# The last layer's context keys and values prepared in the first feed-forward instead of the opening, with all orders planned anew

## The chip, the cores and the metric

The kernel runs on the 8 cores of one Trainium2 chip, without any exchange between them. Each pair of cores has one of the 4 batches; each core of a pair computes half (256) of its 512 tokens to the end. The metric is the device time of the slowest core in microseconds, the median of several executions. An execution profiled on its slowest core gives the trace that is read here.

## What is computed

Four layers in sequence, on x (4 x 512 x 128, float32) and a context of 77 rows of width 128 per batch:

```python
x = L0(x, ctx)       # self-attention, cross-attention, gated feed-forward (sigmoid gate)
x = L1(x, ctx)       # self-attention, cross-attention, ReLU feed-forward, norms after each
x = L2(x, ctx)       # cross-attention and norm
x = L3(x, ctx)       # the last layer, with rounded operands:
#   sim  = fq(q, dq) @ fq(k, dk).T * scale,   out = fq(softmax(sim), dw) @ fq(v, dv)
#   fq(x, d) = (clip(round(x / d) + 128, 0, 255) - 128) * d
#   for the cross-attention of L3: k = ctx @ wk, v = ctx @ wv
```

All attentions have 16 heads of width 8. The k and v of each cross-attention hang on the context and a weight alone, so they can be made at any time before the cross-attention that reads them.

## The kernel before

A core keeps activations transposed (feature on the partition, token along the row) and works on its tokens in two streams of 256, s = 0 and 1. The attentions are called L0s, L0c, L1s, L1c, L2c, L3s and L3c (s for self, c for cross); the feed-forwards L0, L1 and L3.

The program has no loop order of its own. `plan()` lists every step with its engine, its duration from a table and what it comes after; `schedule()` is a list scheduler that walks forward in its own modelled time and, on each engine, takes among the steps that could start soonest the one with the largest weight (the longest chain of steps to the end) plus an entry of `LEAD`, a table of some 400 numbers keyed by step, attention and stream. What it decides is the order of each engine's instructions, the PSUM banks, the buffers, and how many filler products TensorE runs ahead of a step where the model sees it idle (L1138: a product of `mean_weights` with itself, whose result nobody reads). On the chip each engine runs its instructions strictly in this order and waits at semaphores.

`context_keys(start)` adds the steps for the context of the four cross-attentions. For L3c these are:
- `context_k` on TensorE (L1201), one product of 128x77;
- `context_integers` on VectorE (L1570, L1573, L1576: scale, clip, subtract; 128x77 each);
- `mask_k` on GpSimd (L1084), which spreads the rounded keys over 16 heads, 128x1232 in bf16;
- `context_v` on TensorE (L1194), one product of 77x128;
- `context_v` on VectorE (L1691 scale, L1694 clip, then L1698 four times, once for each group of heads).

For the other three, VectorE copies v (L1716, L1714), ScalarE copies k, and GpSimd builds blocks of keys (L1079, `context_blocks`). The table of durations has 0.6 us for `context_integers`, 0.3 us for a `context_v` on VectorE and 2.3 us for `mask_k`, and all context steps may start at 14.3 us of modelled time. The banks of `context_k` and `context_v` come from a ring of all eight (`dense()` returns "first" for them).

What is around them in the opening: the projections of L0s (L1177, L1185), their split in parts, the spreading of the parts in rows of terms (L1295, six products a step, evicted by ScalarE, L1455 and L1461), and the first scores of L0s (L1284). Each score fills a pair of banks; there are two such pairs, and VectorE's row maximum (L1722) has to read one before the next score may be written. In the same stretch VectorE sums the columns of the later output weights (L1622, L1624) for GpSimd to centre (L1069).

In the first feed-forward, TensorE computes the gate and linear products (L1232) and the down products (L1240); ScalarE applies the sigmoid (L1512), VectorE the two gatings (L1800, L1807). L0c's other stream is interleaved with it: GpSimd scales one of its outputs (L1091, `out_scale`), which the projections L1264 and L1251 read; L1780 and L1786 are that attention's sums and scaling on VectorE, and L1600 and L1604 the norm.

The masked keys are first read by L1390 and the rounded values by L1410, both in L3c, after 299 us.

Of the kernel before, what the change touches and what calls it, by code (L numbers as in the profile page):

```python
# [156 lines left out]
class Step:  # L157


    def __init__(self, engine, kind, args, takes, after, start):  # L160
# [25 lines left out]
LEAD = {('load', 2): -38.5, ('load', 3): 4.6, ('load', 4): -38.7, ('load', 5): 61.4, ('load', 7): 11.8,  # L186
        ('load', 8): -5.0, ('load', 9): -93.8, ('load', 10): 162.3, ('identity',): -193.6, ('center_vectors',): -3.3,
        ('vectors_centred',): 35.4, ('weight_mean', 'L1s'): 719.9, ('weight_centred', 'L1s'): 0.5,
# [171 lines left out]
def plan():  # L360
# [193 lines left out]

    def context_keys(start):

        for a in CROSS:
            x = add("tensor", "context_k", a, start=start)
            if a in QUANT:
                x = add("vector", "context_integers", a, after=[x])  # L560
# [1412 lines left out]
```

How the kernel before makes its waits and increments, by code:

```python
            @block.sync  # L1008
# [1 line left out]
                def load_weights(c):  # L1010
                    r = slice(*LOAD_COLS[c])
                    sp.dma_start(W[:, r], w_in[:, r]).then_inc(weights_loaded[c], 16)
                sp.dma_start(X[:, 0, :], x_in[:, 0, :]).then_inc(*mark("x_load0", 0, 16))
                sp.dma_start(center[:, :], center_in).then_inc(*mark("center_load", (), 16))
                sp.dma_start(V[:, :], v_in).then_inc(vectors_loaded, 16)
                sp.dma_start(head_of[:, :], head_in).then_inc(*mark("head_of_load", (), 16))
                sp.dma_start(X[:, 1, :], x_in[:, 1, :]).then_inc(*mark("x_load1", 1, 16))
                load_weights(0)
                sp.wait_ge(*at("select_cleared", ()))
                for g in range(GROUPS):
                    r = slice(32 * g, 32 * g + 32)
                    sp.dma_start(select[r, g, :, :, :, :], select_in[r, :, :, :, :]).then_inc(*mark(f"select_load{g}", (), 16))
# [4 lines left out]
                for kind, args in p.of("sync"):
                    if kind == "load":
                        load_weights(*args)
                    elif kind == "store":
                        u, src = args
                        r = slice(128 * u, 128 * u + 128)
                        sp.wait_ge(*at(*src))
                        sp.dma_start(out[:, r], X[:, 0, r]).then_inc(*mark(f"stored{u}", (), 16))
                for u in range(TILES):
                    sp.wait_ge(*at(f"stored{u}", ()))
```

## Time and profile before

| | us |
|---|---|
| median of 3 executions | 336.79 |
| the three | 364.01, 335.98, 336.79 |
| the profiled execution | 335.59 |
| its span on the slowest core (core 2) | 333.7 |
| spans of the eight cores | 331.7 to 333.7 |
| TensorE busy (fillers included) | 311.6 (93%) |
| VectorE busy | 257.6 (77%) |
| ScalarE busy | 237.7 (71%) |
| GpSimd busy | 67.4 (20%) |

The stages on the slowest core, from the trace: the opening until the first score at 17.3 us; L0s until about 66; L0c and the first feed-forward until about 124; L1s until about 171; L1c, the second feed-forward and L2c until about 249; L3s until about 302; L3c and the last feed-forward until 333.7.

The span is the time from the first to the last instruction of the slowest core; the execution's own time is 1.9 us longer. Busy shares are means over stages with different limits, so the value of an edit has to be read from the stage in which it lies. TensorE's share holds the fillers (45.8 us for the whole of L1138), which are idle time with another name.

### The profile page before, as it was taken

The numbers are of one execution on the slowest core, as the hardware profiler recorded it, in microseconds if no ns is written. First come the engines' busy times: TensorE is split into PE (matmuls) and PEld (weight loads), VectorE is DVE, ScalarE is ACT, GpSimd is POOL, SyncE is SP. The second block draws the span as 40 slices with busy tenths as digits, with TensorE's granted clock in tenths as the row PEclk, the third lists the DMA queues.
The fourth block names the chain that finished last, engine by engine and source line by source line (L and its number), as shares of the span: only waits on it lengthen the run. The fifth ranks groups of instructions, "written<-read, shape, count | busy, mean of one in ns | idle before, by whom it ended". The sixth has DMA issues, their size and how long they took to land.

```text
span 333.7 us, 7626 instructions; the slowest of 8 cores (331.7 to 333.7 us)
## 1 busy us (share of the span) xinstructions
PE 311.6 (93%) x2686; PEld 202.7 (61%) x2686; DVE 257.6 (77%) x516; ACT 237.7 (71%) x510; POOL 67.4 (20%) x113
## 2 busy tenths in 40 slices
PE   8969998999999999999999999999998899998696
PEld 8837433354766877643444656776667666566596
DVE  4798999988892777899979875349629899897753
ACT  2736877779459766878878647755972698988765
POOL 9168110000000000000000000000000466666320
PEclk9998999999999999999999999999999999999779
DMA  6980000000000000000000000000000000000000
GB/s 131 232 279 0 2 4 2 2 0 2 0 4 2 0 0 2 2 0 3 2 3 2 0 2 0 3 0 2 0 2 1 2 0 3 0 2 3 1 2 18
DMA packets 3252, 5.95 MB, mean 18 GB/s; under 512 B 784, under 2 KB 1936, under 8 KB 3216
## 3 DMA queue, kind: packets, MB, share of 16 engines
q1 hardware_dynamic: 3216, 5.46, 6.1%
q8 instruction: 24, 0.39, 0.5%
q14 instruction: 12, 0.10, 0.1%
HBM read 5.33 MB, written 0.13 MB: 16 GB/s over the span
## 4 chain that ended last, share of the span: by engine, by line
PE 70%; DVE 21%; ACT 4%; issue 4%; POOL 0%; ACTq 0%; DVEq 0%; POOLq 0%
PE banks L1333 11%; PE banks L1224 7%; PE banks L1295 6%; PE banks L1138 6%; PE banks L1317 6%; DVE neg_max L1722 5%; PE banks L1232 5%; PE banks L1211 4%; PE banks L1264 4%; PE banks L1284 4%; PE banks L1161 3%; PE banks L1170 2%; PE banks L1177 2%; PE banks L1358 2%; DVE L0s_terms L1736 2%
## 5 line engine op out<-in xcount | busy, mean ns | idle before, releaser
L1492 ACT ACTIVATE probs<-banks 128x512 f32<-128x512 f32 x128 | 70.3, 595 | 15.5 <-PE banks L1317 14.2
L1722 DVE TENSOR_REDUCE neg_max<-banks 128x2 f32<-128x1024 f32 x64 | 75.7, 1217 | 6.4 <-PE banks L1284 6.1
L1138 PE MATMUL banks<-mean_weights 128*128 128x128 f32 x270 | 45.8, 304 | 1.2 <-POOL complement L1045 1.2
L1091 POOL TENSOR_TENSOR hidden<-hidden,out_sums 128x256 f32<-128x256 f32 x10 | 7.3, 735 | 190.5 <-ACT out_sums L1505 190.5
L1138 PEld LDWEIGHTS banks<-mean_weights 128*128 128x128 f32 x270 | 39.5, 212 | 8.3 <-issue 5.5
L1333 PE MATMUL banks<-probs,v_ones 128*32 128x256 f32 x512 | 39.6, 390 | 0.1
L1533 ACT ACTIVATE probs<-banks,neg_max_scaled,quant_scalars 128x512 f32<-128x512 f32 x32 | 24.6, 776 | 6.2 <-POOL neg_max_scaled L1106 6.2
L1224 PE MATMUL banks<-identity,cross_scores 128*77 128x128 f32 x144 | 25.4, 281 | 0.1
L1295 PE MATMUL banks<-parts,term_rows 128*128 128x256 bf16 x192 | 25.4, 283 | 0.0
L1224 PEld LDWEIGHTS banks<-identity,cross_scores 128*77 128x77 f32 x144 | 17.7, 147 | 8.6 <-issue 3.8
L1113 POOL TENSOR_SCALAR probs<-probs,prob_reciprocals 128x512 f32<-128x512 f32 x32 | 21.7, 692 | 5.5 <-DVE prob_reciprocals L1827 4.8
L1647 DVE TENSOR_REDUCE neg_max<-banks 128x8 f32<-128x616 f32 x24 | 19.0, 793 | 4.9 <-PE banks L1211 4.7
L1295 PEld LDWEIGHTS banks<-parts,term_rows 128*128 128x128 bf16 x192 | 18.1, 101 | 5.6 <-issue 3.1
L1484 ACT ACTIVATE probs<-banks 77x512 f32<-77x512 f32 x32 | 17.8, 587 | 4.0 <-PE banks L1224 3.9
L1819 DVE TENSOR_REDUCE neg_max<-banks 128x2 f32<-128x1024 f32 x16 | 19.4, 1216 | 1.4 <-PE banks L1347 1.2
L1317 PE MATMUL banks<-L1s_terms 50*128 50x256 bf16 x128 | 19.5, 273 | 0.8 <-ACT probs L1492 0.7
L1358 PE MATMUL banks<-identity,probs 128*128 128x128 f32 x128 | 19.3, 278 | 0.8 <-DVE L0s_terms L1736 0.4
L1317 PE MATMUL banks<-L0s_terms 50*128 50x256 bf16 x128 | 19.2, 273 | 0.8 <-ACT probs L1492 0.3
L1333 PEld LDWEIGHTS banks<-probs,v_ones 128*32 128x32 f32 x512 | 10.8, 108 | 14.1 <-issue 12.3
L1211 PE MATMUL banks<-context_key_blocks,cross_queries 64*128 64x308 f32 x96 | 17.9, 457 | 1.3 <-DVE cross_scores L1649 1.1
L1600 DVE SCALAR_TENSOR_TENSOR normed<-banks,centred_vectors,rest 128x256 f32<-128x256 f32 (+1 forms) x16 | 7.2, 447 | 13.9 <-ACT rest L1437 13.9
L1477 ACT ACTIVATE cross_scores<-cross_scores 128x616 f32<-128x616 f32 x18 | 12.9, 718 | 6.4 <-DVE cross_scores L1649 6.3
(170 smaller groups left out, 626.2 us busy)
## 6 DMA issues: line engine op xcount, KB each, us to landing
weights<-weights_in SPq DMA_DIRECT2D x3, 512.0 KB, 10.5
weights<-weights_in SPq DMA_DIRECT2D x3, 256.0 KB, 9.7
weights<-weights_in SPq DMA_DIRECT2D x1, 704.0 KB, 7.8
weights<-weights_in SPq DMA_DIRECT2D x1, 448.0 KB, 10.3
weights<-weights_in SPq DMA_DIRECT2D x2, 192.0 KB, 7.6
term_rows<-term_rows_in SPq DMA_DIRECT2D x4, 96.0 KB, 3.6
weights<-weights_in SPq DMA_DIRECT2D x1, 320.0 KB, 10.9
x<-x_t SPq DMA_DIRECT2D x2, 128.0 KB, 2.5
```

Of the source, the lines that this page charges most:

```text
L1113: nc.gpsimd.tensor_scalar(r, r, qrec[:, u, PAIR * n + e:PAIR * n + e + 1], MAGIC, ALU.mult, ALU.add).then_inc(*mark("int_rounded", args))
L1138: nc.tensor.matmul(banks[:, place, 0:128], mean_w[:, :], mean_w[:, :], start=True, stop=True)
L1211: i = nc.tensor.matmul(banks[:, p.place[kind, args] + b, 0:CHUNK], XQ[r, s, 128 * u:128 * u + 128], k, start=True, stop=True)
L1224: i = nc.tensor.transpose(bank((kind, args))[0:CTX, S * j + 128 * u:S * j + 128 * u + 128], E[:, n:n + CTX], ident[:, :])
L1295: i = nc.tensor.matmul(bank((kind, args))[:, S * b:S * b + S], select[:, g, "qk".index(w), part, b, :].bitcast(BF16), parts[:, s, part if ...
L1317: i = nc.tensor.matmul(bank((kind, args))[:, S * b:S * b + S], terms(a, "k", h, ROWS)[:, 128 * kt:128 * kt + 128], terms(a, "q", h, ROWS)[ ...
L1333: i = nc.tensor.matmul(half(("pv_bank", (a, s, pair)))[VW * j:VW * j + VW, :], v_tile(a, kt)[:, GROUP * g + j, :], (head_probs(args, j) if ...
L1358: i = nc.tensor.transpose(bank((kind, args))[:, 128 * kt:128 * kt + 128], P[:, unit(u, n) % PROB_SLOTS, k:k + 128], ident[:, :])
L1492: nc.scalar.activation(P[:, p.place["probs", (a, s, g, kt)], SEQ * e:SEQ * e + SEQ], bank(("score_t", args)), ACT.Exp, scale=SCALE[a]).the ...
L1533: nc.scalar.activation(P[:, m % PROB_SLOTS, SEQ * e:SEQ * e + SEQ], banks[:, p.place["int_score", args[:3]] + e, :], ACT.Exp, scale=quant( ...
L1722: nc.vector.tensor_reduce(nmax[:, ATTENTIONS.index(a), s, u, h:h + PAIR], banks[:, place:place + PAIR, :], AX.X, ALU.max, negate=True).the ...
L1819: nc.vector.tensor_reduce(nmax[:, ATTENTIONS.index(a), 0, u, pair_heads(n)], banks[:, place:place + PAIR, :], AX.X, ALU.max, negate=True). ...
```

## The change

The steps of L3c's context get a later start in modelled time, 95 us in place of 14.3, and the whole `LEAD` table is replaced. The durations, the starts of all other steps, the rings of banks and the emitting code are the same; no instruction is added or dropped but for the fillers, whose number follows from the gaps in the plan.

```diff
@@ the table of leads, 131 lines replaced by 133 @@
-LEAD = {('load', 2): -38.5, ('load', 3): 4.6, ('load', 4): -38.7, ('load', 5): 61.4, ('load', 7): 11.8,
+LEAD = {('load', 2): 2.7, ('load', 3): -25.5, ('load', 4): 23.3, ('load', 5): 20.8, ('load', 7): -111.6,
...
-        ('context_v', 'L2c'): -35.5, ('context_k', 'L3c'): 406.8, ('context_integers', 'L3c'): -107.2,
-        ('mask_k', 'L3c'): -14.6, ('context_v', 'L3c'): 48.7, ('context_blocks', 'L0c'): -21.2,
+        ('context_v', 'L2c'): -9.4, ('context_k', 'L3c'): 62.4, ('mask_k', 'L3c'): 91.9, ('context_v', 'L3c'): 48.1,
...
@@ -320,6 +322,7 @@
 SHIFTED_TAKES = {"cross_max": 0.9, "cross_exp": 0.45, "cross_sum": 0.72}
+QUANT_CONTEXT = 95.0
 LOADS_FROM, LOADS_EACH = 14.0, 1.2
@@ -555,6 +558,7 @@
     def context_keys(start):

         for a in CROSS:
+            start = QUANT_CONTEXT if a in QUANT else start
             x = add("tensor", "context_k", a, start=start)
             if a in QUANT:
                 x = add("vector", "context_integers", a, after=[x])
```

`CROSS` is (L0c, L1c, L2c, L3c) and `QUANT` is (L3s, L3c), so that the new start holds for L3c alone.

## Rows read from the trace of the kernel before

**Rows 1.** Page, part 1: busy time, share of the span, instructions

```profile
PE 311.6 (93%) x2686; PEld 202.7 (61%) x2686; DVE 257.6 (77%) x516; ACT 237.7 (71%) x510; POOL 67.4 (20%) x113
```

**Rows 2.** Windows: stretch, its length, busy us (instructions) by engine, TensorE clock, DMA

```profile
17.29:22.30 5.01, 2.02 (x17) 1.21 (x17) 4.97 (x11) 1.25 (x2) 2.99 (x2) 1.00 0.95 331
22.30:50.00 27.70, 27.04 (x250) 14.00 (x254) 26.49 (x44) 19.57 (x36) 11.79 (x18) 0.94 0.06 21
...
100.00:125.00 25.00, 24.80 (x150) 18.92 (x148) 13.93 (x36) 19.23 (x38) 0.73 (x1) 1.00 0.00 1
```

**Rows 3.** Timeline of the opening: start, duration, engine, line, operation, idle before

```profile
15.93 0.30 DVE L1570 TENSOR_SCALAR context_k_rounded<-banks,quant_scalars 128x77 f32<-128x77 f32 x1 [0.32 <-PE banks L1201]
16.27 0.20 DVE L1573 TENSOR_SCALAR context_k_rounded<-context_k_rounded 128x77 f32<-128x77 f32 x1
...
16.50 0.20 DVE L1576 TENSOR_SCALAR context_integers<-context_k_rounded 128x77 bf16<-128x77 f32 x1
...
16.86 2.25 POOL L1084 TENSOR_TENSOR context_k_masked<-context_integers,head_of_row 128x1232 bf16<-128x1232 bf16 x1 [7.59 <-DVE context_integers L1576]
16.88 0.34 DVE L1691 TENSOR_SCALAR context_v_rounded<-banks,quant_scalars 77x128 f32<-77x128 f32 x1
...
17.25 1.93 DVE L1694 TENSOR_SCALAR context_v_rounded<-context_v_rounded 77x128 f32<-77x128 f32 x1
...
17.29 0.61 PE L1284 MATMUL banks<-L0s_terms 48*128 48x512 bf16 x4
...
17.83 1.48 PE L1295 MATMUL banks<-parts,term_rows 128*128 128x256 bf16 x12
...
19.07 1.22 POOL L1079 TENSOR_TENSOR context_key_blocks<-context_keys,head_of_row 128x616 f32<-128x616 f32 x1
19.22 1.35 DVE L1698 TENSOR_SCALAR v_integers<-context_v_rounded 77x32 bf16<-77x32 f32 x4
...
21.02 1.21 DVE L1722 TENSOR_REDUCE neg_max<-banks 128x2 f32<-128x1024 f32 x1
...
22.30 0.13 PEld L1284 LDWEIGHTS banks<-L0s_terms 48*128 48x128 bf16 x2 [3.26 <-DVE neg_max L1722]
```

**Rows 4.** Lines L1694 and L1698 alone: durations ns min/median/max

```profile
L1694 DVE TENSOR_SCALAR hidden<-hidden x2: 293/294/294, 254.6 to 258.8; 128x256 f32<-128x256 f32 x2
...
L1698 DVE TENSOR_SCALAR v_integers<-context_v_rounded x4: 166/167/1095, 19.2 to 20.4; 77x32 bf16<-77x32 f32 x4
```

**Rows 5.** Chain of work that ended last: start, us, what

```profile
15.71 0.20 PE banks L1201 x2
...
22.72 1.85 PE banks L1295 x12
...
25.11 2.33 PE banks L1295 x12
...
27.77 1.42 PE banks L1295 x12
```

**Rows 6.** Windows, finer: the clock after the opening and in the last layer

```profile
24.00:25.00 1.00, 1.00 (x5) 0.20 (x3) 1.00 (x2) 0.51 (x2) 1.00 (x2) 0.50 0.07 20
...
314.00:316.00 2.00, 1.80 (x15) 1.63 (x16) 0.69 (x4) 2.00 (x13) 1.51 (x4) 0.50 0.00 0
316.00:320.00 4.00, 4.00 (x24) 3.98 (x24) 2.06 (x7) 1.59 (x6) 2.90 (x5) 0.50 0.02 4
```

**Rows 7.** Timeline and windows at the start of the first feed-forward

```profile
106.86 0.73 POOL L1091 TENSOR_TENSOR hidden<-hidden,out_sums 128x256 f32<-128x256 f32 x1 [12.93 <-ACT out_sums L1505]
...
109.94 0.59 PE L1264 MATMUL banks<-hidden,centred_weights 128*128 128x256 f32 x2
...
100.00:104.00 4.00, 4.00 (x34) 3.27 (x36) 0.92 (x3) 3.69 (x9) 0.00 (x0) 1.00 0.00 0
104.00:108.00 4.00, 4.00 (x40) 2.42 (x36) 1.29 (x4) 3.75 (x7) 0.73 (x1) 1.00 0.02 4
```

**Rows 8.** Windows of L1138 (fillers) on TensorE: stretch, length, busy, clock

```profile
100.00:125.00 25.00, 1.99 (x12) 1.00 0.00 1
```

More of the change, by code:

```diff
@@ L185 @@
 CHOICE = 0.05
-LEAD = {('load', 2): -38.5, ('load', 3): 4.6, ('load', 4): -38.7, ('load', 5): 61.4, ('load', 7): 11.8,
-        ('load', 8): -5.0, ('load', 9): -93.8, ('load', 10): 162.3, ('identity',): -193.6, ('center_vectors',): -3.3,
-        ('vectors_centred',): 35.4, ('weight_mean', 'L1s'): 719.9, ('weight_centred', 'L1s'): 0.5,
[110 rows of a table removed]
-        ('down', 'L3', 0): 48.4, ('ff_add', 'L3', 0): -122.1, ('store', 0, ('x_add', ('L3', 0))): -66.5,
[10 rows of a table removed]
-        ('down', 'L3', 1): -229.5, ('ff_add', 'L3', 1): 196.5, ('store', 1, ('x_add', ('L3', 1))): 26.3}
+LEAD = {('load', 2): 2.7, ('load', 3): -25.5, ('load', 4): 23.3, ('load', 5): 20.8, ('load', 7): -111.6,
+        ('load', 8): -43.3, ('load', 9): -193.7, ('load', 10): 222.0, ('identity',): 138.9,
+        ('center_vectors',): -14.7, ('vectors_centred',): -15.2, ('weight_mean', 'L1s'): 100.6,
[112 rows of a table added]
+        ('ff_add', 'L3', 0): 117.7, ('store', 0, ('x_add', ('L3', 0))): 13.3, ('center', 'L3n2', 1): -187.7,
[10 rows of a table added]
+        ('store', 1, ('x_add', ('L3', 1))): 3.5}
 X_LOADED, WEIGHTS_LOADED, FIRST_LOADS_ISSUED = (4.9, 5.7), (6.0, 14.3), 5.5
```

239 rows, old and new, of the table LEAD are left out of this document.

## The prediction

> **What bounds the kernel now.** I read the busy time first [rows 1]: TensorE 93%, VectorE 77%. Neither settles anything, as TensorE's share holds fillers. The windows by stage say more [rows 2]. From 22.3 to 50 us (L0s) both are full, TensorE 27.04 and VectorE 26.49 of 27.70. From 100 to 125, where the moved work goes, TensorE has 24.80 of 25 and VectorE only 13.93. One stretch falls out of the pattern: 17.29 to 22.30. There VectorE is full (4.97 of 5.01) while TensorE works 2.02 and no filler runs. The timeline shows why [rows 3]. TensorE writes two scores at 17.29 (four products), spreads terms until 17.83 + 1.48 = 19.31, and then has nothing: its next score needs a pair of banks, the first row maximum L1722 starts only at 21.02, and the next score comes at 22.30 after 3.26 us of idle. VectorE in the meantime is at L3c's context. So the end is set there by VectorE's queue in front of the first row maximum, and everything behind it (VectorE's 32 row maxima of L0s, and all that follows) is moved by that.
>
> **What is taken out of the opening.** VectorE's instructions for L3c are L1570 0.30, L1573 0.20, L1576 0.20, L1691 0.34, L1694 1.93 and the four of L1698 1.35: 4.32 us [rows 3]. Two are far from their own price. L1694 took 1.93 us on 77x128, while on 128x256 it takes 0.294; the first L1698 took 1.095, its neighbours 0.167 [rows 4]. L1694 ended at 19.18, and GpSimd's mask L1084 at 16.86 + 2.25 = 19.11; the slow L1698 started at 19.22 and so ended at 20.31, with GpSimd's L1079 ending at 19.07 + 1.22 = 20.29 [rows 3]. Both were held until GpSimd was through, and some 1.7 + 0.9 = 2.6 us of the 4.32 are waiting of that kind.
>
> The Trainium skill, "SBUF — State Buffer", section "Who interferes with whom", gives the reason: VectorE in a mode that uses two ports and GpSimd take one shared port pair as an exclusive lock, and the later of the two stands still until the other's instruction ends. The trace agrees. By that rule the move does not cure the collision: the mask is released by the same three instructions behind which the clip L1694 stands, wherever they are put, so 2.6 us would be lost again in the feed-forward; by the rows alone it need not be lost. What that would cost here is the second case below.
>
> How much earlier does the first row maximum start? From VectorE's side: the copies of the other contexts stay (L1716 and L1714), so it could start at once when a score is there. From TensorE's side: the scores start at 17.29, less L3c's two products; a `context_k` step takes 0.20 on the path [rows 5], two such steps about 0.4, so 16.9; four products in 0.61 end at 17.5, the first two at about 17.2, and a hand-over as short as that from L1576 (ending 16.70) to L1084 (16.86) [rows 3] puts the row maximum at about 17.4 to 17.5 rather than 21.02: 3.5 us. But the third score then waits for TensorE itself, whose spread would end at 19.31 - 0.4 = 18.9 rather than letting it go at 22.30: 3.4 us. The ends are 3.0 (without the 0.4 us of products) and 4.3 (all of VectorE's removed time). I take **3.3 us**, near the lower bound as both engines meet there.
>
> Does it carry? TensorE's idle of 3.26 us is followed by a granted clock of 0.50, the 1.2 GHz level, at 24 to 25 us [rows 6], and twelve products of the spread took 1.85 and 2.33 there, against 1.42 at full clock [rows 5]. The idle goes, so the slow stretch should go too, which gives TensorE another 0.43 + 0.91 = 1.3 us over two such dozens. I count nothing for it: VectorE has no idle worth a word there (26.49 of 27.70) [rows 2] and is what the scores wait for. Zero to 1.3 us is the bound. VectorE's row maxima run back to back after that, so the 3.3 us arrive at L0c whole.
>
> **What is added to the feed-forward.** The new start is 95 us of modelled time, and the steps of L3c have only L3c's chain behind them, so that the planner takes them when nothing else is ready. TensorE: two products, about 0.4 us [rows 5], where it is full [rows 2] but for 12 fillers of 1.99 us [rows 8]; the cost is 0 if they take a filler's place, 0.4 if not. VectorE: 4.32 less the 2.6 of waiting is 1.7 us; between 100 and 108 us it works 0.92 + 1.29 = 2.2 of 8 [rows 7], so 5.8 us of idle cover even the full 4.32. Without that cover it would cost 1.7 to 4.3. GpSimd: the mask of 2.25 stands in the same queue as `out_scale`, L1091, at 106.86 to 107.59, whose product L1264 reads it at 109.94 [rows 7]: 2.3 us of slack against 2.25. A wait for L3c's products is in front of whatever VectorE has next (the gating of the feed-forward or L1604 of the norm), by at most one instruction held to 1.93 us. I take **0.5 us**; the bounds are 0 and 1.93 + 0.4 = 2.3.
>
> **The new orders.** All leads are new, and the instructions are the same, so what can change is where engines wait. No row shows it. The nearest price is in the last layer: from 314 to 320 us TensorE has 5.80 us of work at the 1.2 GHz level [rows 6], which at full clock would be 2.9. A better order there could give 2.9 back, a worse one could make another such stretch elsewhere. I take **0**, with 2.9 to either side. The planner has 0.3 us for a `context_v` on VectorE, where L3c's took 3.6 [rows 3]; with that step out of the opening, plan and chip agree better there, which is a reason that the new order should be carried out as planned.
>
> **The sum.** 335.6 (the profiled execution) - 3.3 + 0.5 + 0 = 332.8. The median of the three was 1.2 above the profiled execution, so 334.0 against 336.8, a gain of 0.8%.
>
> **The cases.**
> 1. The forecast: opening 3.3 us shorter, the added work nearly hidden. 334.0, by itself 332 to 335.5. Chance 0.50.
> 2. The collision comes back. L1694 and a L1698 are held by the mask again, and a gating or a norm that the feed-forward's products wait for stands behind them: 2.3 to 3.3 us given back, 336.0 + 0.3 = about 336.5. For it: the order of the steps is the same, so the hold is nearly sure; against: 5.8 us of VectorE's idle around it [rows 7]. Chance 0.16.
> 3. The new order also does better later, above all in the last layer, where the slow clock of 314 to 320 goes [rows 6]: 334.0 - 2.9 = 331.1, and with the 1.3 of the opening's clock 329.8. Chance 0.17.
> 4. The new order does worse in the last layer or in L3s by one such stretch: 334.0 + 2.9 = 336.9. Chance 0.09.
> 5. The other side, slower. The moved steps stop TensorE in the feed-forward as they did in the opening: VectorE spends all 4.32 us [rows 3] ahead of a gating, TensorE idles about 3 us and comes back at the low level, where two dozen spread products were 1.3 us dearer [rows 5]. Then 334.0 - 0.5 + 4.3 + 1.3 = 339.1. [...] Chance 0.08.
>
> That the steps land elsewhere is part of the cases: later than 125 us they would be in L1s beside row maxima, at 1.7 to 4.3 us of a full VectorE, which is case 2 or 5.
>
> **How the numbers follow.** The likeliest is case 1, 334.0. The range goes from 329.5 (case 3 nearly whole) to 338.5 (cases 2 and 4 whole, case 5 left out), and leaves out about 0.15. A difference of 2% (6.7 us, under 330.1 or over 343.5) is about what a measurement of this kernel can tell from no change. Below lies the outer half of case 3, 0.09; above only case 5 with another loss on top, 0.03; the rest is 0.88.
>
> **What would show it.** In the new trace the first L1722 should start at about 17.5, no idle of TensorE over 1 us should follow the first scores, and the clock from 23 to 27 us should be 1.00. L0s's last products and L0c's should come 3.3 us earlier. L1570 to L1698 for the context and L1084 should stand between 100 and 120, with L1694 over 1 us if the collision is back, and L1084 should not push L1091 so far that L1264 waits. TensorE's idle and fillers from 95 to 125 tell case 1 from 2 and 5. The clock from 300 us on tells 3 from 4. I am wrong in the main step if L1722 starts at 17.5 and L0c does not come about 3 us earlier, and in the sum if the stages after 125 us change their lengths by more than 2 us together.

## The result, and the profile after

| | before | after |
|---|---|---|
| median of 4 runs, us | 336.45 | 333.20 |
| ratio | | 0.9907 (0.9881 to 0.9932) |
| the profiled execution, us | 335.59 | 333.53 |
| spans of the eight cores, us | 331.7 to 333.7 | 328.8 to 330.8 |

A gain of 0.9%, with 0.8% forecast. Some executions, as the one of 364.01 us before, are 4 to 8% longer than the others, and the ratios leave them out. The lines of the kernel after are those of before plus four: L1722 is L1726 now, L1694 is L1698, L1698 is L1702, L1084 is L1088.

Page of the kernel after, part 1, and its windows on core 2 (columns as in [rows 2]):

```profile
PE 310.0 (94%) x2676; PEld 201.6 (61%) x2676; DVE 256.2 (77%) x516; ACT 237.9 (72%) x510; POOL 67.3 (20%) x113
...
17.00:22.00 5.00, 4.62 (x39) 3.08 (x38) 4.93 (x10) 2.84 (x5) 4.88 (x7) 1.00 0.95 316
22.00:50.00 28.00, 27.18 (x271) 13.45 (x269) 27.44 (x47) 21.23 (x41) 8.14 (x14) 1.00 0.06 22
100.00:125.00 25.00, 24.87 (x148) 19.29 (x145) 15.85 (x45) 19.22 (x37) 1.68 (x2) 1.00 0.01 2
...
314.00:316.00 2.00, 2.00 (x14) 1.98 (x14) 1.12 (x3) 0.33 (x1) 1.80 (x4) 0.50 0.03 8
316.00:320.00 4.00, 4.00 (x45) 3.77 (x44) 1.59 (x5) 3.79 (x8) 0.24 (x1) 0.93 0.00 0
```

In the opening (17 to 22 us) TensorE works 4.62 of 5.00 us where it had 2.02 of 5.01 [rows 2], and the clock of L0s is 1.00 instead of 0.94. The busy sums of the page hardly moved, as the same instructions run.

The opening on core 2 of the kernel after, timeline:

```profile
16.16 2.58 POOL L1083 TENSOR_TENSOR context_key_blocks<-context_keys,head_of_row 128x616 f32<-128x616 f32 x2 [6.87 <-ACT context_keys L1473]
...
16.50 1.15 DVE L1642 TENSOR_TENSOR parts<-rest,parts 128x256 bf16<-128x256 f32 x1
...
17.80 0.81 PE L1299 MATMUL banks<-parts,term_rows 128*128 128x256 bf16 x6 [0.38 <-DVE parts L1642]
...
18.55 0.60 PE L1288 MATMUL banks<-L0s_terms 48*128 48x512 bf16 x4
...
19.19 4.72 DVE L1726 TENSOR_REDUCE neg_max<-banks 128x2 f32<-128x1024 f32 x4
```

TensorE's stop before the third score is gone, and the first row maxima run four in a row. The 3.26 us of [rows 3] are the idle time of the weight loads; between the products themselves it was 3.01 us. Core 2 before, timeline:

```profile
22.33 0.39 PE L1284 MATMUL banks<-L0s_terms 48*128 48x512 bf16 x2 [3.01 <-DVE neg_max L1722]
22.65 1.92 PE L1295 MATMUL banks<-parts,term_rows 128*128 128x256 bf16 x12
...
25.05 2.40 PE L1295 MATMUL banks<-parts,term_rows 128*128 128x256 bf16 x12
```

But in the kernel after the first row maximum is at 19.2 us, not at 17.5: the new order has a split and a spread in front of the first score, which stands at 18.55, where before it was at 17.29 [rows 3].

The moved steps on core 2 of the kernel after, timeline:

```profile
95.49 0.34 PE L1205 MATMUL banks<-context,weights 128*128 128x77 f32 x2
...
96.81 0.34 DVE L1695 TENSOR_SCALAR context_v_rounded<-banks,quant_scalars 77x128 f32<-77x128 f32 x1
...
97.18 0.22 DVE L1698 TENSOR_SCALAR context_v_rounded<-context_v_rounded 77x128 f32<-77x128 f32 x1
...
97.44 0.43 DVE L1702 TENSOR_SCALAR v_integers<-context_v_rounded 77x32 bf16<-77x32 f32 x4
...
98.35 0.20 DVE L1580 TENSOR_SCALAR context_integers<-context_k_rounded 128x77 bf16<-128x77 f32 x1
...
98.70 2.25 POOL L1088 TENSOR_TENSOR context_k_masked<-context_integers,head_of_row 128x1232 bf16<-128x1232 bf16 x1 [7.97 <-DVE context_integers L1580]
...
103.11 0.73 POOL L1095 TENSOR_TENSOR hidden<-hidden,out_sums 128x256 f32<-128x256 f32 x1 [2.16 <-ACT out_sums L1509]
```

They landed in L0c, some 5 us ahead of the feed-forward. VectorE does the values first and the keys last, so the mask is released when the clip is through: the clip takes 0.22 us (1.93 before) and the four of L1702 0.43 (1.35 before) [rows 3]. `mask_k` ends at 100.95, and L1095 waits for ScalarE, not for it.

Where the time went is read from all cores, as the first context product starts between 14.2 and 16.1 us, by core and execution. The table has means over the eight cores of start times in the timelines (us), for all the profiled kernels that the text below returns to:

```
kernel                         first  first    last   first     first  first  span
                               score  row max  score  up prod.  score  score
                               L0s    L0s      L0s    of FF     L1s    L3s
before                         17.1   20.8     72.6   105.6     128.1  258.2  332.9
after                          18.7   19.3     69.1   105.1     125.1  255.5  330.0
e1_moved_pinned                16.6   17.0     68.0   101.4     124.0  254.2  328.6
e2_keys_first                  17.1   17.5     68.5   101.9     124.4  254.6  328.9
e3_mask_later                  16.9   18.0     69.8   102.9     125.4  255.5  329.4
e4_leads_only                  19.4   23.2     74.8   108.7     139.8  280.1  354.6
e5_start_only                  17.8   18.7     70.6   105.1     129.0  259.0  333.7
e6_in_first_ff                 16.9   17.4     68.3   101.4     129.5  259.7  334.3
e7_after_blocks_later          18.3   19.0     69.2   105.2     125.2  255.6  330.1
e8_other_contexts              16.6   17.0     68.2   103.3     125.8  255.9  330.1
e9_fillers                     17.1   20.8     71.8   104.8     127.3  257.5  332.2
e10_scores_first               17.9   19.1     70.5   106.3     126.4  256.7  330.8
e11_scores_first_blocks_later  17.8   18.4     70.2   106.0     126.0  256.4  330.5
e12_in_l1s                     16.9   17.3     68.3   101.3     123.8  255.0  329.6
```

After against before: L0s is through 3.5 us earlier (72.6 - 69.1), where "through" means that its last score has started. (The bounds of stages given ahead of the prediction are rougher: on core 2 the last score of L0s starts at 72.8 us and the first of L1s at 128.4, not at about 66 and 124, since the two streams and the stages overlap.) From there to L1s it is 56.0 against 55.5, to L3s 130.4 against 130.1, to the end 74.5 against 74.7. So 2.9 us of span are left: 3.5 gained in the opening and L0s, 0.6 given back behind them.

### The profile page after: what moved, and what is told of

It is laid out like the page before. It is cut to its first block, busy times and chain, and to the rows that moved or that the text cites. A ratio compares the mean times of both kernels' runs of the same rounds, so it can differ in the third digit from the quotient of the medians.

```text
span 330.7 us, 7606 instructions; the slowest of 8 cores (328.8 to 330.8 us)
## 1 busy us (share of the span) xinstructions
PE 310.0 (94%) x2676; PEld 201.6 (61%) x2676; DVE 256.2 (77%) x516; ACT 237.9 (72%) x510; POOL 67.3 (20%) x113
## 4 chain that ended last, share of the span: by engine, by line
PE 62%; DVE 25%; ACT 6%; issue 5%; POOL 1%; ACTq 0%; DVEq 0%; POOLq 0%
PE banks L1337 10%; DVE neg_max L1726 8%; PE banks L1228 7%; PE banks L1142 6%; PE banks L1321 5%; PE banks L1236 4%; PE banks L1215 4%; PE banks L1268 4%; PE banks L1299 3%; PE banks L1288 3%; PE banks L1165 2%; PE banks L1181 2%; ACT probs L1496 2%; PE banks L1362 2%; DVE L0s_terms L1740 2%
## 5 line engine op out<-in xcount | busy, mean ns | idle before, releaser
L1726 DVE TENSOR_REDUCE neg_max<-banks 128x2 f32<-128x1024 f32 x64 | 75.4, 1217 | 5.7 <-PE banks L1288 5.6
L1142 PE MATMUL banks<-mean_weights 128*128 128x128 f32 x260 | 44.3, 304 | 1.2 <-POOL complement L1049 1.2
L1095 POOL TENSOR_TENSOR hidden<-hidden,out_sums 128x256 f32<-128x256 f32 x10 | 7.3, 727 | 179.6 <-ACT out_sums L1509 179.6
L1142 PEld LDWEIGHTS banks<-mean_weights 128*128 128x128 f32 x260 | 38.2, 211 | 8.6 <-issue 5.6
L1299 PE MATMUL banks<-parts,term_rows 128*128 128x256 bf16 x192 | 24.0, 273 | 0.4 <-DVE parts L1642 0.4
L1299 PEld LDWEIGHTS banks<-parts,term_rows 128*128 128x128 bf16 x192 | 17.5, 98 | 5.6 <-issue 3.6
L1321 PE MATMUL banks<-L1s_terms 50*128 50x256 bf16 x128 | 20.2, 272 | 0.6 <-ACT probs L1496 0.2
L1321 PE MATMUL banks<-L0s_terms 50*128 50x256 bf16 x128 | 19.5, 273 | 0.7 <-ACT probs L1496 0.4
L1362 PE MATMUL banks<-identity,probs 128*128 128x128 f32 x128 | 19.3, 278 | 0.8 <-DVE L0s_terms L1740 0.4
L1362 PEld LDWEIGHTS banks<-identity,probs 128*128 128x128 f32 x128 | 14.0, 141 | 4.4 <-ACT L0s_terms L1547 1.5
```

The costliest lines, as they stand in the source:

```text
L1142: nc.tensor.matmul(banks[:, place, 0:128], mean_w[:, :], mean_w[:, :], start=True, stop=True)
L1299: i = nc.tensor.matmul(bank((kind, args))[:, S * b:S * b + S], select[:, g, "qk".index(w), part, b, :].bitcast(BF16), parts[:, s, part if ...
L1321: i = nc.tensor.matmul(bank((kind, args))[:, S * b:S * b + S], terms(a, "k", h, ROWS)[:, 128 * kt:128 * kt + 128], terms(a, "q", h, ROWS)[ ...
L1362: i = nc.tensor.transpose(bank((kind, args))[:, 128 * kt:128 * kt + 128], P[:, unit(u, n) % PROB_SLOTS, k:k + 128], ident[:, :])
L1726: nc.vector.tensor_reduce(nmax[:, ATTENTIONS.index(a), s, u, h:h + PAIR], banks[:, place:place + PAIR, :], AX.X, ALU.max, negate=True).the ...
```

## The experiments

Each was timed beside the kernel before on its chip, whose median was 335.74 us for e1, e3, e4 and e5, 336.19 for e2, e6, e7 and e8, and 335.87 for e9 to e12. Most hold the order of every engine to that of a first plan but for a few steps that are moved by hand. They add this to a kernel, and differ in `MOVES`, each entry of which reads: engine, step, the step behind which it is put.

```diff
@@ in plan() @@
+    first = planned(None)
+    return planned(moved_orders({e: first.of(e) for e in TAKES}))
@@ in schedule(p, order) @@
+            if order:
+                n = len(p.of_engine[e])
+                todo = [x for x in todo if order[e][n:n + 1] == [(x.kind, x.args)]]
```

**e1_moved_pinned: the move alone.** The order of before, with L3c's five context steps in L0c, values ahead of keys as in the kernel after.

```diff
+MOVES = [('tensor', ('context_k', ('L3c',)), ('turn_x', ('L0c', 1, 0, 1))),
+         ('tensor', ('context_v', ('L3c',)), ('context_k', ('L3c',))),
+         ('vector', ('context_v', ('L3c',)), ('out_scale', ('L0c', 0, 1))),
+         ('vector', ('context_integers', ('L3c',)), ('context_v', ('L3c',))),
+         ('gpsimd', ('mask_k', ('L3c',)), ('out_scale', ('L0c', 0, 0)))]
```

> The order of every engine is that of the kernel before, with L3c's five context steps taken out of the opening and put into L0c, where VectorE is idle; on VectorE the values come ahead of the keys. Theory A (the gain is the opening's, made by taking these steps out): the first row maximum starts 3 us earlier than 21.0, nothing is given back, and the time is 336.2 - 3.2 = 333.0 us, ratio 0.990 to 0.991. Theory B (the gain is that of the new orders): within 0.7 us of before, ratio 0.998 to 1.002.

331.03 us, ratio 0.9855 (0.9835 to 0.9874). That is 4.7 us by the medians (4.3 by the spans), 2 us better than theory A of the expectation and more than the kernel after gained. Its opening on core 2, timeline:

```profile
16.23 0.60 PE L1306 MATMUL banks<-L0s_terms 48*128 48x512 bf16 x4
...
16.66 1.23 DVE L1744 TENSOR_REDUCE neg_max<-banks 128x2 f32<-128x1024 f32 x1
...
18.18 0.39 PE L1306 MATMUL banks<-L0s_terms 48*128 48x512 bf16 x2
```

On the mean of the cores the first row maximum comes 3.8 us earlier than before, L0s is through 4.6 earlier, and the stages behind take 56.0, 130.2 and 74.4 us: the same lengths as in the kernel after. Between the two kernels lies 1.4 us of span, of which 1.1 is there by the end of L0s. The move is worth 4.7 us, and the replaced table of leads costs part of it.

**e4_leads_only and e5_start_only: the two halves of the change.** e4 is the kernel after without the new start; e5 is the kernel before with it.

```diff
@@ e4, against after @@
-            start = QUANT_CONTEXT if a in QUANT else start
@@ e5, against before @@
+QUANT_CONTEXT = 95.0
+            start = QUANT_CONTEXT if a in QUANT else start
```

> The kernel after with its new table of leads, but with L3c's context steps allowed in the opening again, the schedule planned from that. Theory A: the 3.2 us are lost again, 336.2 or more, ratio 1.000 (up to 1.01, as these leads were not made for that start). Theory B (new leads carry the gain): 333.2, ratio 0.991.

> The kernel before with its old leads and only the later start of L3c's context steps, the schedule planned anew from that. Theory A: the opening gives its 3.2 us; a replanned order with leads not made for it may give back 0 to 3, so 333 to 336, ratio 0.991 to 1.000. Theory B: no gain or a loss, ratio 1.000 to 1.01.

e4: 357.81 us, ratio 1.0651 (1.0627 to 1.0676). e5: 336.72, ratio 1.0019 (1.0002 to 1.0037). Neither half gains, and e4 is far beyond the 1.01 that was expected at most. With the new leads but the old start, L0s to L1s takes 65.0 us (55.5 before) and L1s to L3s 140.3 (130.1 before). e5 does get L0s through 2.0 us earlier, but needs 58.4 us from there to L1s. One place of it, on core 2:

```profile
83.37 0.69 DVE L1747 COPY probs<-banks 77x512 f32<-77x512 f32 x1 [2.71 <-PE banks L1226]
```

VectorE waits 2.71 us for transposes (L1226) that TensorE reaches only behind products of L0s. Not every wait of e5 was followed. What the two runs show is that this table of leads does not do without its start, and the old one does not do with it: the effect of a start can't be read from a plan made with the other's table. Only a pinned order, as in e1, shows what moving the steps is worth.

**e3_mask_later: is it the waiting for GpSimd, or the work?** The order of before; only `mask_k` is taken out of the opening, so that all of VectorE's steps stay but none meets the mask. So that nothing else on GpSimd takes its place beside them, the blocks of L1c go later as well.

```diff
+MOVES = [('gpsimd', ('mask_k', ('L3c',)), ('out_scale', ('L0c', 0, 0))),
+         ('gpsimd', ('context_blocks', ('L1c',)), ('weight_centred', ('L0c',)))]
```

> The order before, with the mask of L3c's keys alone moved on GpSimd into L0c, and GpSimd's block of keys for L1c put behind its first centring of weights, so that GpSimd does nothing beside VectorE's clip and subtraction of L3c's values, which stay in the opening. If the waiting of VectorE for GpSimd is a wait of 2.6 us of the 4.3 (L1694 1.93 and the first L1698 1.10), these two fall to about 0.2 us each, the first row maximum starts at about 18.5, and the time is 336.2 - 2.5 = 333.7, ratio 0.992 to 0.994. If the long durations are VectorE's own (for instance a cost of its first use of that form), both stay long and the ratio is 1.000.

333.18 us, ratio 0.991 (0.9888 to 0.9933). VectorE in its opening, core 2, timeline:

```profile
16.99 0.22 DVE L1713 TENSOR_SCALAR context_v_rounded<-context_v_rounded 77x128 f32<-77x128 f32 x1
...
17.24 0.43 DVE L1717 TENSOR_SCALAR v_integers<-context_v_rounded 77x32 bf16<-77x32 f32 x4
...
18.12 1.21 DVE L1741 TENSOR_REDUCE neg_max<-banks 128x2 f32<-128x1024 f32 x1
...
19.43 0.39 PE L1303 MATMUL banks<-L0s_terms 48*128 48x512 bf16 x2 [0.39 <-DVE neg_max L1741]
```

The clip falls from 1.93 to 0.22 and the four instructions of L1717 from 1.35 to 0.43: 2.63 us of waiting, as much as was worked out from [rows 3, 4]. The row maximum comes 2.8 us earlier on the mean of the cores, and the time falls by 2.6. So more than half of the move's 4.7 us comes without a step of VectorE or TensorE moved. That 2.6 meets 2.63 is closer than the parts allow: TensorE's stop is gone here too, and with it the slow clock (1.00 on core 2 from 17 to 26 us), while GpSimd's blocks, now later, hold another of VectorE's instructions for 0.9 us (L1643, shown at the end). (The profiled spans differ by 3.5 us, 332.9 and 329.4; the medians of all runs are the surer measure.)

**e2_keys_first: the collision brought back in L0c.** e1, but with keys ahead of values on VectorE as in the opening of before.

```diff
-         ('vector', ('context_v', ('L3c',)), ('out_scale', ('L0c', 0, 1))),
-         ('vector', ('context_integers', ('L3c',)), ('context_v', ('L3c',))),
+         ('vector', ('context_integers', ('L3c',)), ('out_scale', ('L0c', 0, 1))),
+         ('vector', ('context_v', ('L3c',)), ('context_integers', ('L3c',))),
```

> As e1_moved_pinned, but on VectorE L3c's keys come ahead of its values, as they did in the opening, so that GpSimd's mask runs beside the clip and the four subtractions. If the wait is for GpSimd's running instruction, the clip takes some 1.9 us again in L0c; as VectorE is idle around it, at most 1 us reaches the end: 331.0 to 332.0, ratio to before 0.986 to 0.989. If it comes back and stands in front of the residual and the norm, up to 2.3 us: ratio 0.992. If the wait was something of the opening (weights arriving by DMA), both take 0.2 us and the time is that of e1.

332.01 us, ratio 0.9873 (0.9858 to 0.9889). Core 2, timeline:

```profile
96.87 2.25 POOL L1106 TENSOR_TENSOR context_k_masked<-context_integers,head_of_row 128x1232 bf16<-128x1232 bf16 x1 [7.33 <-DVE context_integers L1598]
...
97.02 2.18 DVE L1716 TENSOR_SCALAR context_v_rounded<-context_v_rounded 77x128 f32<-77x128 f32 x1
...
99.58 0.47 DVE L1816 SCALAR_TENSOR_TENSOR x<-banks,vectors,x 128x256 f32<-128x256 f32 x1
```

The collision is back: the clip ends at 99.20, 0.08 behind the mask's 99.12. It costs nothing that can be seen: from L0s to L1s 55.9 us, against e1's 56.0, and the intervals of the two ratios overlap. The 0.3 us by which its span is longer than e1's are there before L0s ends (its context products start 0.5 later). VectorE is idle around that place in L0c (e1 has it at work for 1.78 us from 97 to 102, e2 for 4.30), and the wait fits in.

**e6_in_first_ff and e12_in_l1s: the same steps in other places.** The order of before again. In e6 they stand where the forecast had them, in the first feed-forward, keys first; in e12 among L1s's row maxima, values first.

```diff
@@ e6 @@
+MOVES = [('tensor', ('context_k', ('L3c',)), ('gate', ('L0', 0, 3, ('norm_out', ('L0n3', 0))))),
+         ('tensor', ('context_v', ('L3c',)), ('context_k', ('L3c',))),
+         ('vector', ('context_integers', ('L3c',)), ('out_sums', ('L0c', 1, 1))),
+         ('vector', ('context_v', ('L3c',)), ('context_integers', ('L3c',))),
+         ('gpsimd', ('mask_k', ('L3c',)), ('out_scale', ('L0c', 1, 0)))]
@@ e12 @@
+MOVES = [('tensor', ('context_k', ('L3c',)), ('score', ('L1s', 0, 1, 0, 0))),
+         ('tensor', ('context_v', ('L3c',)), ('context_k', ('L3c',))),
+         ('vector', ('context_v', ('L3c',)), ('row_max', ('L1s', 0, 1, 0, 0))),
+         ('vector', ('context_integers', ('L3c',)), ('context_v', ('L3c',))),
+         ('gpsimd', ('mask_k', ('L3c',)), ('out_scale', ('L0c', 1, 0)))]
```

> The order before, L3c's steps pinned inside the first feed-forward: TensorE's two products behind the four gate products, VectorE's keys and then values directly ahead of the first gating, so that the wait for GpSimd stands in front of the gatings. The case of the prediction in which the moved steps stop TensorE: VectorE spends 4.3 us there, of which some 3 us reach the end, 331.0 + 3 = 334 us, ratio 0.994 (0.992 to 1.000). If the feed-forward has cover: 331.0 to 332.0, ratio 0.986 to 0.989.

> The order before with L3c's steps in L1s, behind a row maximum, where VectorE is nearly full; values ahead of keys, so no wait for GpSimd. What the steps cost where VectorE has no room: their 1.7 us on VectorE reach the end, 331.0 + 1.7 = 332.7, ratio 0.990 to 0.992; if VectorE does not set the pace there, 331.0, ratio 0.986.

e6: 337.48 us, ratio 1.0037 (1.0022 to 1.0052). The whole gain of the opening is given back, more than was expected: 61.2 us from L0s to L1s, 5.2 more than e1. Core 2, timeline and windows:

```profile
105.19 2.18 DVE L1716 TENSOR_SCALAR context_v_rounded<-context_v_rounded 77x128 f32<-77x128 f32 x1
...
107.75 1.65 DVE L1822 SCALAR_TENSOR_TENSOR hidden<-banks,vectors,hidden 128x256 f32<-128x256 f32 x4
...
108.28 1.22 PE L1183 MATMUL banks<-x,centering 128*128 128x256 f32 x2 [3.02 <-DVE hidden L1822]
...
106.00:108.00 2.00, 0.00 (x0) 0.00 (x0) 1.97 (x6) 0.66 (x2) 1.29 (x1) 0.94 0.01 4
108.00:110.00 2.00, 1.72 (x4) 1.46 (x5) 1.40 (x4) 0.00 (x0) 0.00 (x0) 0.50 0.00 0
110.00:112.00 2.00, 2.00 (x8) 1.63 (x8) 0.21 (x1) 0.00 (x0) 0.00 (x0) 0.71 0.00 0
```

The gating (L1822) stands behind the held clip, TensorE has nothing for 3.02 us, and then works at 0.50 of its clock: two centering products took 1.22 us, where in e2, without such a stop, the same took 0.70. This is the fifth case of the forecast, with 3.64 us on VectorE in place of 4.32. How much of it is the place and how much the hold was not separated: no run has the values first at this place.

e12: 331.86 us, ratio 0.9886 (0.9871 to 0.9901). L1s to L3s is 131.2 us against e1's 130.2: 1.0 us (1.1 against before) for 1.68 us of VectorE instructions, with no collision. Beside row maxima the steps are dearer than in L0c, but not at full price.

e12 also shows what the steps cost in L0c, as it has none there: from L0s to L1s it takes the 55.5 us of before, e1 56.0. On core 2 the two run alike up to L3c's products. First e1, then e12, timeline:

```profile
93.56 0.34 PE L1223 MATMUL banks<-context,weights 128*128 128x77 f32 x2
93.74 0.38 PE L1216 MATMUL banks<-weights,context 128*77 128x128 f32 x2
93.96 0.60 PE L1183 MATMUL banks<-x,centering 128*128 128x256 f32 x2
...
93.56 0.60 PE L1183 MATMUL banks<-x,centering 128*128 128x256 f32 x2
```

TensorE is full there in both (5.00 of 5.00 us from 92 to 97), so its next products come 0.40 us later in e1: the cost is that of TensorE's two products, not VectorE's.

**e8_other_contexts: more of the same?** e1, and the context steps of L1c and L2c moved to L0c as well.

```diff
+         ('tensor', ('context_k', ('L1c',)), ('context_v', ('L3c',))),
+         ('tensor', ('context_k', ('L2c',)), ('context_v', ('L3c',))),
+         ('tensor', ('context_v', ('L2c',)), ('context_v', ('L3c',))),
+         ('tensor', ('context_v', ('L1c',)), ('context_v', ('L3c',))),
+         ('vector', ('context_v', ('L2c',)), ('context_v', ('L3c',))),
+         ('vector', ('context_v', ('L1c',)), ('context_v', ('L3c',))),
+         ('scalar', ('context_k', ('L2c',)), ('x_exp', ('L0c', 1, 1, 1))),
+         ('scalar', ('context_k', ('L1c',)), ('x_exp', ('L0c', 1, 1, 1))),
+         ('gpsimd', ('context_blocks', ('L2c',)), ('mask_k', ('L3c',))),
+         ('gpsimd', ('context_blocks', ('L1c',)), ('mask_k', ('L3c',)))]
```

> As e1_moved_pinned, with the context steps of L1c and L2c (products, ScalarE's and VectorE's copies, GpSimd's blocks) moved to the same place in L0c too. They take 0.8 us of TensorE and 0.6 of VectorE out of the opening ahead of the first row maximum. If the same theory holds for them: 331.0 - 0.6 = 330.4, ratio 0.984. If L0c has no room on TensorE and ScalarE, where they are nearly full: 331.0 to 332, ratio 0.986 to 0.989.

333.48 us, ratio 0.9917 (0.99 to 0.9934). The first score and row maximum come no earlier than in e1 (16.6, 17.0), and L0s to L1s takes 57.6 us, 1.6 more. As its context products started 0.6 us later than e1's on the mean, a few tenths of gain could be covered by that; the loss behind L0s is not touched by it. Both expectations fell. L0c took one set of these steps for 0.5 us, and the two more for another 1.6.

**e9_fillers: what the low clock alone costs.** The kernel before, with 12 more fillers (24 instructions) where TensorE had its 3.01 us of idle.

```diff
     schedule(p)
+    third = ("score", ("L0s", 0, 0, 0, 1))
+    p.spare[third], p.warm[third] = (5, ("spread_k", ("L0s", 0, 1))), 12
```

> The kernel before with 12 filler products on TensorE ahead of its third score, in the 3.26 us in which it waited; nothing else differs. It measures what the slow clock after that wait costs by itself. If the clock is what the runs have over the 3.3 us of the prediction: the clock from 23 to 27 us stays at 1.00 and the time falls by 0.5 to 1.3 us, ratio 0.996 to 0.9985. If VectorE hides it: ratio 1.000 (0.999 to 1.001).

334.62 us, ratio 0.9964 (0.9951 to 0.9978): 1.2 us by the medians, 0.8 us by the end of L0s. Core 2, timeline and window:

```profile
18.72 2.94 PE L1140 MATMUL banks<-mean_weights 128*128 128x128 f32 x24
...
21.93 1.48 PE L1297 MATMUL banks<-parts,term_rows 128*128 128x256 bf16 x12
...
24.00:25.00 1.00, 1.00 (x11) 0.78 (x9) 0.96 (x4) 0.60 (x2) 0.60 (x2) 1.00 0.19 72
```

The clock stays at 1.00 where it was 0.50 [rows 6], and a dozen of the spread takes 1.48 us where the timeline of before, shown with the result, has 1.92 and 2.40. The row maximum comes no earlier, so this is the clock alone.

**e7, e10 and e11: what costs the new order its time in the opening.** Two suspects: GpSimd's blocks, beside which `parts` (L1642) took 1.15 us on core 2, and the spread of stream 1's queries that was put ahead of the first score. The kernel after, with its order pinned and one or both moved.

```diff
@@ e7 @@
+MOVES = [('gpsimd', ('context_blocks', ('L2c',)), ('weight_centred', ('L2c',))),
+         ('gpsimd', ('context_blocks', ('L1c',)), ('weight_centred', ('L2c',))),
+         ('gpsimd', ('context_blocks', ('L0c',)), ('weight_centred', ('L2c',)))]
@@ e10; e11 has both lists @@
+MOVES = [('tensor', ('spread', ('L0s', 1, 'q', 0)), ('spread', ('L0s', 0, 'k', 1))),
+         ('scalar', ('spread_q', ('L0s', 1, 0)), ('spread_k', ('L0s', 0, 1)))]
```

> The kernel after with its orders pinned and GpSimd's three blocks of context keys moved behind its centring for L2c (some 42 us), so that VectorE's last part of L0s (1.25 us in the opening, 0.41 elsewhere) is not beside them. If that subtraction waits for GpSimd, it takes 0.41, the first scores come 0.8 us earlier, and of the time 0.5 to 1.0 us goes: ratio to before 0.988 to 0.989 against 0.991. If it has nothing to do with GpSimd, nothing changes.

> The kernel after with its orders pinned, but with the spread of q of L0s's second stream moved from ahead of the first two scores to behind them, as it stood in the kernel before (its eviction on ScalarE moved with it). If the 1.4 us that the kernel after is behind e1_moved_pinned lie in its opening order (first score at 18.7 against 16.6 us): the first score comes at some 17.7 or earlier, and the time falls by 0.7 to 1.4 us, ratio to before 0.986 to 0.9885. If they lie elsewhere: 0.9907 as the kernel after.

> As e10_scores_first, and GpSimd's three blocks of context keys behind its centring for L2c as in e7. If only one of the two counts, the time is that of e10; if VectorE's wait beside the blocks also holds the start of L0s up, another 0.5 us less, ratio 0.985 to 0.987.

e7: 333.24 us, ratio 0.9908 (0.989 to 0.9926). e10: 333.23, 0.9922 (0.9909 to 0.9936). e11: 333.53, 0.9937 (0.9925 to 0.995). None is faster than the kernel after. In e7 on core 2 `parts` takes 0.41 us, yet the last score of L0s is where it was (69.2 against 69.1); its context products started 0.3 later on the mean, so a gain of that size could hide there:

```profile
17.26 0.41 DVE L1662 TENSOR_TENSOR parts<-rest,parts 128x256 bf16<-128x256 f32 x1
```

In e10 the first score comes 0.8 us earlier (17.9), but L0s ends 1.4 later. Core 2, timeline:

```profile
23.09 1.22 DVE L1745 TENSOR_REDUCE neg_max<-banks 128x2 f32<-128x1024 f32 x1 [0.88 <-PE banks L1307]
...
24.83 1.23 DVE L1745 TENSOR_REDUCE neg_max<-banks 128x2 f32<-128x1024 f32 x1 [0.52 <-PE banks L1307]
```

The spread has to be made at some time; put behind the first scores it is VectorE that waits for the later ones, 0.88 and 0.52 us. The expectations for e10 and e11 fell, and that for e7 fell in its time. What in the new order costs the 1.1 us up to the end of L0s against e1 stays open.

## Why the prediction held, and where its steps did not

The time was 333.2 against 334.0, inside the range and in the first case. That the sum came so close is partly luck, as it was carried by errors that cancel: by spans 0.5 us more at the row maximum, 0.8 by the clock and 0.2 at the end on one side, 1.4 lost to the new orders on the other.

- **The opening, 3.3 us.** L0s is through 3.5 us earlier, so the size is right for this kernel. The way to it was not: the first L1726 was to start at about 17.5 and starts at 19.3 on the mean (18.7 for the first score, 1.6 later than before). What the step described, the move in the order of before, is e1: row maximum at 17.0, 3.8 us earlier, where 3.5 had been worked out from VectorE's side and 3.3 taken near the lower bound, "as both engines meet there". In the kernel after, the row maximum is only 1.5 us earlier, and 2.0 of the 3.5 us are made up within L0s: some 0.8 by the clock (below, if it is worth here what it is in e9), the rest somewhere in the new order, which was not followed further.
- **"Both were held until GpSimd was through", 2.6 us.** Right: e3 takes away 2.63 us of durations by moving the mask and a block of keys on GpSimd, and e2 brings the long clip back elsewhere.
- **The clock, counted at nothing.** Wrong. "VectorE has no idle worth a word there" was the reason; e9 measured 0.8 us by the end of L0s and 1.2 by the medians, near the bound of 1.3. The stop ahead of it was 3.01 us between products; the 3.26 that the prediction gives is that of the weight loads. With the 3.8 of the row maximum, 0.8 makes the 4.6 us of e1's L0s.
- **The feed-forward, 0.5 us.** L0s to L1s is 0.5 longer in the kernel after, and in e1, where no step was held. The size agrees, and of its two parts one: the bound of 0.4 for two products on a full TensorE is what e1 and e12 show. The wait of the feed-forward for a held instruction did not come, as the steps stand in L0c at 95 to 101 us. (The 12 fillers that they might have replaced [rows 8] are 12 instructions, which are six fillers.) That "5.8 us of idle cover even the full 4.32" was a wrong way to measure: between 100 and 108 us VectorE has that idle in sum, but e6 put the same six kinds of instruction there, 3.64 us with the held clip, and lost 5.2. What matters is which instruction stands next in the queue, and who waits for it.
- **The collision that "would be lost again".** I took the order of VectorE's steps as fixed, keys first; the planner put values first. Then the mask's release is the last of VectorE's steps, and nothing is behind it to be held. The rule of the Trainium skill ("SBUF — State Buffer", section "Who interferes with whom") tells who blocks when two such instructions overlap; that they had to overlap was my own addition. e2 has the collision in L0c, at 2.18 us for the clip, at no cost in time.
- **The new orders, counted at nothing.** By spans they cost 1.4 us against e1 (330.0 and 328.6), by ratios 0.5%, well within the 2.9 allowed; but 1.1 of it is in the opening and L0s, not in the last layer, the only place I had looked for it. From the first score of L3s to the end both have the 74.4 to 74.7 us of before, though on core 2 the clock of 316 to 320 us rose from 0.50 [rows 6] to 0.93. Case 3 did not occur: that stretch was not worth 2.9 us.
- **The fifth case** was given 0.08 and e6 shows its mechanism: the held clip ahead of a gating, 3.02 us without a product, the low clock behind it. What it needed was the place, which is the planner's choice. e5, the same start with the old leads, gave all of its gain back too, though not by this way, as far as the trace was followed.

The upper end of the range was not added up rightly: cases 2 and 4 whole give about 339.4, and case 5 alone 339.1, both over the 338.5 that it names. The result does not touch this.

In sum, by spans: -3.8 for the row maximum and -0.8 for the clock, +0.5 behind it and, to e1's 328.6, 0.2 less in L3s and after; then +1.4 for the orders. That is 330.0, 2.9 less than 332.9; the forecast had 2.8.

The fastest version is e1, at 331.03 us: the move alone, in the order of before. It beats both kernels.

## What to carry to other kernels

Before pricing a move, subtract what its instructions wait for another engine: here 2.6 of 4.3 us of VectorE's work were waiting, and moving GpSimd's steps alone bought more than half of the gain. Idle in a stretch says little about whether steps fit there: the same five steps cost 0.5 us in L0c, with the collision or without, 1.1 us in L1s without it, and 5.7 us just ahead of a gating with it (stages against those of before). And where a planner's table is replaced together with an edit, pin the old order and apply the edit alone, or its value and the table's are mixed up.

## What the runs showed of the hardware

- VectorE's smallest instructions can be held by GpSimd too. In e3 a scaling of 128x2 values (L1643) took 1.06 us instead of 0.17, and ended at 23.54 us, when GpSimd's blocks ended (23.51). Core 2, timeline:

```profile
21.11 2.40 POOL L1098 TENSOR_TENSOR context_key_blocks<-context_keys,head_of_row 128x616 f32<-128x616 f32 x2
...
22.48 1.06 DVE L1643 TENSOR_SCALAR weight_means<-weight_means 128x2 f32<-128x2 f32 x1
```

- An addition of two operands in SBUF is held as well: `parts` took 1.15 us beside GpSimd's blocks in the kernel after (1.15 to 1.25 over the eight cores) and 0.41 without them in e7. The Trainium skill's "SBUF — State Buffer", section "Who interferes with whom", has VectorE's second SBUF input come through the interface that GpSimd reads by, and these two rows agree. VectorE's row maxima beside the same GpSimd work kept their 1.2 us (e1, 1.23 at 16.66 us).
- After 3.02 us without a product TensorE's clock was at 0.50 (1.2 GHz) from 108 to 110 us in e6, and 0.71 on the mean of the next two. After 3.01 us before, it was at 0.50 from 24 to 25 us [rows 6]; in e9, with fillers in that gap, it stayed at 1.00.
